# Feed-forward batches 0 to 2 normalised, and the ternary weights loaded, inside the last attention batches

### Which function is being tuned?

```python
mod = (silu(c) @ wmod).reshape(32, 6, 1, 256)
sa, ca, ga, sb, cb, gb = mod[:, 0], ..., mod[:, 5]        # ga and gb are kept at least 0.25 from zero
h = layernorm(x) * (1 + ca) + sa
x = x + ga * attention(h, Wqkv, Wout)                     # 16 heads of 16, causal, ALiBi slopes
h = layernorm(x) * (1 + cb) + sb                          # first normalisation
x = x + gb * ffn(h)
# ffn(h):
h = layer_norm(h, ln1_g, ln1_b)                           # second normalisation
h = gelu(h @ ternary(w1).T + b1)                          # hidden 1024
out = layer_norm(h, ln2_g, ln2_b) @ ternary(w2).T + b2
```

### What does the change do?

While attention's last two batches run, their pipeline goes on with two further "loads": x1 of batches 0 and 1 go into the two x tiles in place of new batches, and x1 of batch 2 into half of v_ones[0] (x1 of batch 3 into the other half). ScalarE normalises them as it does attention's batches; GpSimd scales and shifts them and VectorE applies the second normalisation in place. The ternary weights are loaded over k_st[0], and four small parameter tensors into kept tiles. The feed-forward block starts at b = -1 in place of -5, transposes these three batches from where they are, and normalises batches 3 and up itself as before. The attention block no longer waits at its end for the store of batch 31's x1; the first x1 load of the second block does (batch 4). The bias matmuls move behind the first transposes, and the other factors ahead on VectorE.

```diff
@@ attention, SyncE
+                elif NB <= b + 2 < NB + 2:
+                    wait(sp, hlo_ok, KC * (b + 1))
+                    sp.wait_ge(x1_out[par], 16)
+                    sp.dma_start(x[par][:, :, :], x1_d[b + 2 - NB]).then_inc(x_in[par], 16)
+                if b == NB - 1:
+                    for tile in range(2):
+                        sp.wait_ge(stacked[tile], 6 * 16 * NB)
+                    for i in range(3):
+                        sp.dma_start(shift_scale(i), mod_rows[i, 3 * C:5 * C]...).then_inc(late_rows_in, 16)
+                if b == NB:
+                    sp.wait_ge(pv_ps, GROUPS * (NB - 1))
...
+                    sp.dma_start(ahead[2], x1_d[2]).then_inc(late_x_in, 16)
+                    sp.dma_start(half_of(v_ones[0], 1), x1_d[3]).then_inc(late_in, 16)
+                    sp.wait_ge(ex_ps, GROUPS * UNITS * (NB - 1))
+                    sp.dma_start(keep["k_st"]..., io["tern"]).then_inc(late_in, 16)
+                    for n in ("ln1_g", "ln1_b", "ln2_g", "ln2_b"):
+                        sp.dma_start(keep[n][:, :], io[n]).then_inc(late_in, 16)
...
-            for i in range(2):
-                sp.wait_ge(x1_out[i], 16 * (NB // 2))
+            sp.wait_ge(late_in, 16 * 6)
+            sp.wait_ge(x1_out[0], 16 * (NB // 2))
@@ attention, GpSimd
+            def scale_and_shift(i):
+                pool.wait_ge(xhat_ok, NB + i + 1)
+                pool.wait_ge(late_rows_in, 16 * 3)
+                pool.tensor_tensor(ahead[i], ahead[i], shift_scale(i)[:, 1, :]..., ALU.mult)
...
+                pool.tensor_tensor(ahead[i], ahead[i], shift_scale(i)[:, 0, :]..., ALU.add)
+            def inverse_std_h(i):
+                pool.wait_ge(h_aggr_ok, i + 1)
+                wait(pool, h_ok, i)
...
+                    if (b, s) == (NB, 0):
+                        inverse_std(NB + 2)
+                    if s == 0 and b + 1 in (NB, NB + 1):
+                        scale_and_shift(b + 1 - NB)
+                    if s == 1 and b + 1 in (NB, NB + 1):
+                        inverse_std_h(b + 1 - NB)
+                    if (b, s) == (NB, 1):
+                        scale_and_shift(2)
+                    if (b, s) == (NB, 2):
+                        inverse_std_h(2)
@@ attention, ScalarE
-                        if s == 0 and u < NT and prep:
+                        if s == 0 and u < NT and loaded(b + 1):
                             normalise_x(b + 1, (par + 1) % 2, u)
+                        if (b, s) == (NB, 1) and 2 <= u < 2 + NT:
+                            normalise_x(NB + 2, par, u - 2)
@@ attention, VectorE
+                        if (b, s) == (NB, 0) and 2 <= u < 2 + NT:
+                            statistics(NB + 2, 0, par, u - 2)
+                        if (b, s, u) == (NB, 0, 7):
+                            mean_and_variance(NB + 2)
+                        i = b + 1 - NB
+                        if i in (0, 1):
+                            if s == 1 and 2 <= u < 2 + NT:
+                                statistics_h(i, u - 2)
+                            if s == 1 and u == 7:
+                                mean_and_variance_h(i)
+                            if i == 0 and s == 2 and u >= 6:
+                                normalise_h(i, u - 6)
+                        if (b, s, u) == (NB, 1, 9):
+                            for t in range(NT):
+                                normalise_h(1, t)
+                        if (b, s) == (NB, 2) and 2 <= u < 2 + NT:
+                            statistics_h(2, u - 2)
+                        if (b, s, u) == (NB, 2, 7):
+                            mean_and_variance_h(2)
+                        if (b, s) == (NB + 1, 0) and u < NT:
+                            normalise_h(2, u)
@@ feed-forward
-    base = [sb(f"f_base{i}", [P, NT, C]) for i in range(3)]
+    base = [keep["x"][0], keep["x"][1], half_of(keep["v_ones"], 0)]
-    BATCHES = range(-5, NB + 4)
+    READY = 3
+    BATCHES = range(-1, NB + 4)
+    def fresh(n):
+        return READY <= n < NB
...
+            def bias_rows():
+                pe.wait_ge(bias_l_ok, 1)
...
             for b in BATCHES:
...
+                    if (b, t) == (-1, 0):
+                        bias_rows()
```

More of the change, by code:

```diff
@@ L108, in attention_phase @@
     half_pow = sb("half_pow", [P, NT])
-    x = [sb(f"x{i}", [P, NT, C]) for i in range(2)]
+    x = keep["x"]
     stats = sb("stats", [P, NT, 6])
+    h_stats, h_mean_var = sb("h_stats", [P, NT, 6]), sb("h_mean_var", [P, NT, 2])
+    h_var_eps, h_rstd = sb("h_var_eps", [P, NT]), sb("h_rstd", [P, NT])
     mean_var = sb("mean_var", [P, NT, 2])
@@ L118, in attention_phase @@
     q_st = [sb(f"q_st{i}", [P, PAIRS, T], F32R) for i in range(2)]
-    k_st = [sb(f"k_st{i}", [P, PAIRS, T], F32R) for i in range(2)]
-    v_ones = [sb(f"v_ones{i}", [P, NT, HEADS, 32]) for i in range(2)]
+    k_st = [keep["k_st"], sb("k_st1", [P, PAIRS, T], F32R)]
+    v_ones = [keep["v_ones"], sb("v_ones1", [P, NT, HEADS, 32])]
     probs = [sb(f"probs{i}", [P, UNITS, 512]) for i in range(2)]
@@ L129, in attention_phase @@
     attn_lo = [attn_lo_all[:, T * k:T * k + T] for k in range(KC)]
-    res = [sb(f"res{i}", [P, NT, C]) for i in range(2)]
+    res = [sb("res0", [P, NT, C]), keep["res"]]
+    ahead = [x[0], x[1], half_of(v_ones[0], 0)]
     mx_bank = [pb(f"mx_bank{i}") for i in range(MX_BANKS)]
@@ L148, in attention_phase @@
     gate_in = [sem(f"gate_in{i}") for i in range(2)]
-    x1_out = [sem(f"x1_out{i}") for i in range(2)]
+    x1_out = keep["x1_out"]
+    late_x_in, late_rows_in, late_in = sem("late_x_in"), sem("late_rows_in"), sem("late_in")
+    h_scaled_ok, h_shifted_ok, h_stats_ok, h_aggr_ok, h_var_ok, h_rstd_ok, h_ok = (
+        sem(n) for n in ("h_scaled_ok", "h_shifted_ok", "h_stats_ok", "h_aggr_ok", "h_var_ok", "h_rstd_ok", "h_ok"))
     stacked = [sem(f"stacked{i}") for i in range(2)]
@@ L168, in there, with loaded, shift_scale @@
         return not isinstance(n, int) or 0 <= n < NB
+    def loaded(n):
+        return 0 <= n < NB + 2
+    def shift_scale(i):
+        return dense[("q_hi", "k_hi", "q_lo")[i]][:, 0, :].bitcast(F32).rearrange("p (a c) -> p a c", a=2)
     def iterations(eng, body, start):
@@ L334, in body @@
                         additive_rows(pool, 1)
[L335 to L344, removed]
+                    if (b, s) == (NB, 0):
[8 more added lines that the diff above has]
+                        inverse_std_h(2)
+                    if s == 3 and loaded(b + 2):
+                        inverse_std(b + 2)
             iterations(pool, body, -2)
@@ L356, in normalise_x @@
                     act.wait_ge(mmr_ok, n + 1)
-                ins = act.activation(x[q][:, t, :], x[q][:, t, :], ACT.Identity, bias=minus_mr[:, t:t + 1], scale=rstd[:, t:t + 1])
+                tile = x[q] if n < NB + 2 else ahead[2]
+                ins = act.activation(tile[:, t, :], tile[:, t, :], ACT.Identity, bias=minus_mr[:, t:t + 1], scale=rstd[:, t:t + 1])
                 if t == NT - 1:
@@ L521, in statistics, with statistics_h, mean_and_variance_h, normalise_h @@
             def statistics(n, half, q, t):
+                tile = x[q] if n < NB + 2 else ahead[2]
                 if t == 0:
-                    dve.wait_ge(x_in[q], 16 * (half + 1))
+                    if n < NB + 2:
+                        dve.wait_ge(x_in[q], 16 * (half + 1))
+                    else:
+                        dve.wait_ge(late_x_in, 16)
                     wait(dve, mmr_ok, n)
                     wait(dve, aggr_ok, n)
-                ins = dve.bn_stats(stats[:, t, :], x[q][:, t, :])
+                ins = dve.bn_stats(stats[:, t, :], tile[:, t, :])
                 if t == NT - 1:
                     ins.then_inc(stats_ok, 1)
+            def statistics_h(i, t):
+                if t == 0:
+                    dve.wait_ge(h_shifted_ok, i + 1)
+                    wait(dve, h_aggr_ok, i)
+                ins = dve.bn_stats(h_stats[:, t, :], ahead[i][:, t, :])
+                if t == NT - 1:
+                    ins.then_inc(h_stats_ok, 1)
+            def mean_and_variance_h(i):
+                dve.wait_ge(h_stats_ok, i + 1)
+                wait(dve, h_ok, i)
+                wait(dve, h_rstd_ok, i)
+                for t in range(NT):
+                    ins = dve.bn_aggr(h_mean_var[:, t, :], h_stats[:, t, :])
+                ins.then_inc(h_aggr_ok, 1)
+            def normalise_h(i, t):
+                if t == 0:
+                    dve.wait_ge(h_rstd_ok, i + 1)
+                ins = dve.tensor_scalar(ahead[i][:, t, :], ahead[i][:, t, :], h_mean_var[:, t, 0:1], h_rstd[:, t:t + 1],
+                                        ALU.subtract, ALU.mult)
+                if t == NT - 1:
+                    ins.then_inc(h_ok, 1)
             def mean_and_variance(n):
@@ L599, in body @@
                                               misc[WO[j] % 2][:, :].rearrange("p (t c) -> p t c", t=2), ALU.add).then_inc(misc_ok[WO[j] % 2], 1)
```

(100 more changed lines are left out.)

90 lines of the change are left out of this document (59 added, 31 removed).

### Where does the old version spend its time?

One profiled execution on the slowest core, in us unless ns is written; L12 is line 12 of the kernel. 1 busy time (PEld: TensorE's weight loads), 2 busy tenths in 40 slices (PEclk: granted clock), 3 DMA queues, 4 the chain that ended last, 5 costly groups with the idle time before them and its releaser, 6 DMA issues. The chain is left out here.

```text
span 2394.3 us, 59849 instructions
## 1 busy us (share of the span) xinstructions
PE 2269.0 (95%) x23622; PEld 1650.0 (69%) x23622; DVE 1702.5 (71%) x4089; ACT 1634.1 (68%) x2958; POOL 863.4 (36%) x1013
## 2 busy tenths in 40 slices
PE   4999999999999999999999999994999999999997
PEld 3566666666666666666666666662799999999996
DVE  5677777777777777777777777764777777777764
ACT  3566676667666766667666766662788888888873
POOL 2222322223222322223222322222566666666643
PEclk8899999999999999999999999997999999999999
DMA  6223322342233322342233322213233333332221
GB/s 239 92 94 104 125 84 84 110 133 89 84 110 113 109 84 90 106 136 84 84 110 121 102 84 100 97 56 117 76 98 99 90 90 89 97 100 89 68 60 47
DMA packets 184394, 235.93 MB, mean 99 GB/s; under 512 B 19858, under 2 KB 127890, under 8 KB 183860
## 3 DMA queue, kind: packets, MB, share of 16 engines
q1 hardware_dynamic: 174916, 227.64, 29.2%
q0 software_dynamic: 9200, 4.47, 0.8%
HBM read 92.33 MB, written 35.85 MB: 54 GB/s over the span
## 5 line engine op out<-in xcount | busy, mean ns | idle before, releaser
L431 ACT ACTIVATE probs<-ex_bank 128x512 f32<-128x512 f32 x1280 | 700.9, 595 | 355.5 <-PE ex_bank L695 351.5
L667 PE MATMUL mx_bank<-k_st,q_st 63*128 63x256 f32 (+2 forms) x2048 | 586.8, 374 | 16.3 <-DVE row_max L552 13.8
L682 PE MATMUL ex_bank<-q_st,k_st 64*128 64x256 f32 (+2 forms) x2048 | 576.3, 370 | 16.4 <-ACT probs L431 15.6
L667 PEld LDWEIGHTS mx_bank<-k_st,q_st 63*128 63x128 f32 x2048 | 307.9, 187 | 180.8 <-DVE row_max L552 57.6
L318 POOL DMA_DIRECT2D q_st<-neg_max x256 | 141.3, 555 | 743.8 <-PE ex_bank L695 633.1
L552 DVE TENSOR_REDUCE row_max<-mx_bank 128x1 f32<-128x512 f32 x512 | 331.1, 684 | 84.0 <-PE mx_bank L695 82.3
L1195 DVE SCALAR_TENSOR_TENSOR f_ulo<-ut_ps,gain,f_uhi 128x512 fp32r<-128x512 f32 x256 | 192.3, 751 | 192.8 <-ACT f_uhi L1059 192.7
L788 PE MATMUL pv_bank<-probs,v_ones 128*32 128x512 f32 (+3 forms) x4096 | 328.5, 438 | 0.3 <-ACT probs L431 0.3
L682 PEld LDWEIGHTS ex_bank<-q_st,k_st 64*128 64x128 f32 x2048 | 298.9, 185 | 42.1 <-ACT probs L431 35.7
L555 DVE TENSOR_REDUCE row_max<-mx_bank 128x1 f32<-128x384 f32 x512 | 280.8, 548 | 0.0
L695 PE MATMUL mx_bank<-masks 64*128 64x64 bf16 (+1 forms) x3584 | 278.5, 197 | 0.0
(11 more groups left out here) (156 smaller groups left out, 4947.5 us busy)
## 6 DMA issues: line engine op xcount, KB each, us to landing
q_st<-dense_q_hi SPq DMA_DIRECT2D x128, 256.0 KB, 2.5
k_st<-dense_k_hi SPq DMA_DIRECT2D x128, 256.0 KB, 3.2
x<-in_x SPq DMA_DIRECT2D x32, 512.0 KB, 5.5
q_st<-dense_q_lo SPq DMA_DIRECT2D x64, 256.0 KB, 2.5
k_st<-dense_k_lo SPq DMA_DIRECT2D x64, 256.0 KB, 3.3
res<-in_x SPq DMA_DIRECT2D x32, 512.0 KB, 4.1
x_rows<-res SPq DMA_DIRECT2D x32, 512.0 KB, 4.5
f_x<-x_rows SPq DMA_DIRECT2D x32, 512.0 KB, 5.0
```

The source lines that it names most:

```text
L431: act.activation(probs[g % 2][:, u, :], ex_bank[u % 2][:, :], ACT.Exp).then_inc(exp_ok, 1)
L667: pe.matmul(bank[:, at:at + keys], q_st[q][rows, pair, P * block_:P * block_ + P], k_st[q][rows, pair, 0:keys], start=(half == 0), stop=False)
L682: pe.matmul(bank[:, at:at + T - first], k_st[q][rows, pair, P * keys:P * keys + P], q_st[q][rows, pair, first:T], start=(half == 0), stop= ...
```

### How long did it take before?

| what | us |
|---|---|
| median of 3 runs (lowest, highest) | 2394.64 (2393.51, 2396.26) |
| the profiled execution: own time | 2396.11 |
| the profiled execution: span in the profile | 2394.3 |
| TensorE (PE) busy | 2269.0 (95%) |
| VectorE (DVE) busy | 1702.5 (71%) |
| ScalarE (ACT) busy | 1634.1 (68%) |
| GpSimd (POOL) busy | 863.4 (36%) |

### What was predicted before the run?

The prediction took a latency chain at the phase boundary, not any engine's throughput, to set the time where the change acts. 23 + 2.5 - 3.5 = 22 us off 2394.6 gave 2372.6 us, range 2365 to 2380.

### What happened to the run time?

New time over old: 0.9903, so faster.

| | us |
|---|---|
| kernel before, median of 4 runs (lowest, highest) | 2395.45 (2393.51, 2396.55) |
| kernel after, median of 4 runs (lowest, highest) | 2370.57 (2367.53, 2374.28) |
| ratio after to before, 95% interval | 0.9903 (0.9891 to 0.9914) |
| the profiled execution after: own time, span | 2374.28, 2372.5 |

The account below looks back on a forecast made before the run.

Parts of the forecast that it names:

- The chain behind the boundary: Attention's end to first up-projection: about 35 us, of which 12 us for the bias row stay, so 23 us are gained.
- The boundary itself: Last add into res to the feed-forward block's first DMA: no wait for the last x1 store, 2.5 of 4.1 us off.
- What the added work costs the end of attention: Attention's tail: last output projection about 3 us later behind GpSimd's added work, VectorE work ahead of last add; 3.5 us back.
- the normalisation of the third batch: VectorE at attention's end: it sits ahead of the last add, counted within the 3.5 us given back.
- The time behind the first up-projection should stay as it was: Rest of the feed-forward block: no change, as each later batch has the same work on the same engines.

### Why was the prediction right, and which of its steps were not?

The change made the kernel 24.9 us faster (2395.45 to 2370.57 us, ratio 0.9903, interval 0.9891 to 0.9914). The main cause is that the normalisations of the first three feed-forward batches no longer stand between the end of attention and the first up-projection: that stretch fell from 34.2 to 9.9 us. The forecast was 2372.6 us, with a range from 2365 to 2380. Its total was right, but two of its terms were mis-sized and one was missing, and these errors cancel in part. That the total came within 2 us is luck to that extent: without the gain from the place of the weights it would have been about 2375 us (an estimate, 2370.6 + 4.5), still in the range.

- **The chain behind the boundary, 23 us expected: right, 24.2 us.** The forecast was 35 us less 12 us that stay; measured were 34.2 and 9.9 us. With all of the change but the load of the ternary weights, the stretch was 14.2 us, and that kernel took 2375.69 us; with the load of the weights alone moved it was 34.0 us, and that kernel took 2393.55 us beside 2393.62 us of the kernel before. With only the weights' load moved, the two normalisations of batch 0 ended 23.4 us behind the boundary, and the first transposes had to wait for them. The weights are worth 0.2 us alone and 4.2 us once the normalisations are gone: two chains ran side by side, and only the longer one counted. The smaller moves of the change (small parameters loaded early, bias matmuls behind the first transposes) were not priced apart. The forecast did not divide the gain between the two; whoever had read the 11.18 us DMA in the chain of waits as the cause would have expected a gain where there was none.
- **The boundary itself, 2.5 us expected: 1.1 us.** From the last add to the first instruction of the second block were 4.09 us and are 2.96 us. Most of the 4.09 us was not the wait for the store.
- **What the added work costs the end of attention, 3.5 us expected: 7.2 us, the term that was most off.** The forecast had the last output projection start about 3 us later, behind GpSimd's queue, and the normalisation of the third batch ahead of the last add. Counted from a store of x1 two iterations ahead, the projection started 7.0 us later (133.3 us for 126.3), and the losses add up over three stages:
  - 1.9 us were gone by the last add of the second to last batch (111.06 us for 109.19), and just as many with scale, shift and second normalisation of batches 1 and 2 left out, so these have no part in it; which of the other added work does stays open.
  - 0.9 us went from there to the last value products, where ScalarE's four added passes stand between the last exponentials; that they are the cause was not tested.
  - From the last value products to the last add the kernel lost 4.5 us (14.5 to 19.0); with the work named above left out the stretch was 15.0 us. Within it, VectorE's four passes over batch 1 took 5.53 us beside GpSimd's, and a reciprocal that TensorE waited for stood behind them; TensorE's eight transposes of attn then ran at half the clock (1.97 us for 1.09).

  The normalisation of the third batch held nothing: it ended at 1644.7 us, and the next add, at 1647.3 us, waited for TensorE. The load of the weights is not the cause: without it in attention the last add came at the same distance (140.0 us). The x1 loads were in every kernel that lost this time, and none was run without them; no wait of TensorE in these stages names a transfer. Nor is it GpSimd's order alone: with the gating of the last weights moved ahead, the last add came 0.5 us sooner and the time was 2371.13 us beside 2371.28 us.
- **"The time behind the first up-projection should stay as it was": wrong, 6.9 us were gained there.** 4.7 us of it lie behind the first output, and 4.5 us of these come from where the ternary weights lie. The change put them into a kept tile that starts at a multiple of 64 bytes; before, they started 32 bytes past one. With only that altered in the kernel before, an output left every 21.21 us in place of 21.36, the stretch fell from 652.45 to 647.96 us, and the time from 2393.62 to 2389.50 us (ratio 0.9983, 0.9974 to 0.9992). The step failed because it compared the instructions and not their operands' addresses.
- **The other 2.2 us of these 6.9 us are mostly not shown to be the change.** From first up-projection to first output the profile before has 63.0 us, with a granted clock of 0.83 from 1710 to 1720 us; the kernel with only the weights aligned has 61.3 us and a clock of 1.00 there, with the same order of work. With only the load of the weights moved it was 61.5 us. How often the kernel before runs with the lower clock there is not known, as it has one profile. What is left, about 0.5 us, stays open.

The sum as measured in one profile of each kernel: -24.2 - 1.1 + 7.2 - 6.9 = -25.0 us, for -23 - 2.5 + 3.5 = -22 us as forecast.

Four VectorE passes took 5.53 us beside GpSimd's and 1.37 us with GpSimd idle. In the 5.53 us, the first two passes took 4.89 us, beside two GpSimd passes of 2.35 and 2.36 us. The Trainium skill's page "SBUF — State Buffer", section "SBUF: two separate sides", says that GpSimd and certain VectorE operations take turns at a shared pair of ports, each holding it for a whole instruction. The trace agrees.

### What carries over to other kernels?

Two chains that run side by side behind a boundary must be priced together: moving the shorter one alone gave 0.2 us, moving it after the longer one gave 4.2 us. Work put into the "idle" tail of an in-order pipeline is paid wherever it stands ahead of an instruction that the tail needs; it cost 7.2 us here, against 24.2 us gained, so look for the next use of each engine and not for its idle share. When a change moves an operand that TensorE streams in its steady state, compare its start address before and after, as 2 ns per matmul over some 2,000 matmuls are 4 us.

### What did the runs show of the hardware that was not expected?

- Matmuls that stream the ternary weights (256 columns, full clock) follow each other every 0.119 us when the weights start 32 bytes past a multiple of 64 bytes, and every 0.117 us when they start at a multiple. Over the 32 batches that is 4.5 us. In another kernel the weights lay at yet another place, again 32 bytes past a multiple of 64, and an output left every 21.33 us. Which coarser alignments would matter too was not tried.
- VectorE's tensor_scalar on 128x256 floats in on-chip memory: four took 1.37 us with GpSimd idle, 2.66 us beside GpSimd's gating, 5.53 us beside its passes over 128x1024, and 6.36 us with the gating put behind these. GpSimd's own passes over 128x1024 stayed at 2.35 to 2.37 us.
- The granted clock in the last 20 us of attention differs between profiles: in that of the kernel with tail work left out, 16 value matmuls took 2.36 us that took 1.28 us in that of the kernel after. Where a difference of a microsecond is read there, compare the matmuls' own durations first.
